# Routing choices kept in SBUF from the routing stage to the last stage, and four send buffers loaded ahead

**Profiler page.** One profiled execution on the slowest core, in us unless ns is written; L12 is line 12 of the kernel. 1 busy time (PEld: TensorE's weight loads), 2 busy tenths in 40 slices (PEclk: granted clock), 3 DMA queues, 4 the chain that ended last, 5 costly groups with the idle time before them and its releaser, 6 DMA issues. The chain is left out here.

```text
span 3104.4 us, 48980 instructions
## 1 busy us (share of the span) xinstructions
PE 2429.8 (78%) x13688; PEld 1423.6 (46%) x13688; DVE 2171.4 (70%) x3983; ACT 1184.8 (38%) x2079; POOL 1563.5 (50%) x2146
## 2 busy tenths in 40 slices
PE   7887699999999999778876777776468880888644
PEld 4554244444344444256654655554245550755322
DVE  5777588778778788346661999999959990224544
ACT  2333166666666666645552222222111110531103
POOL 6777233333333333323330487788707775247762
PEclk9888699999999999989997999888579995989777
DMA  4554623333333333132225011111024322964215
GB/s 132 182 169 149 160 79 110 99 95 108 92 106 104 93 110 89 37 99 81 81 68 198 27 41 41 41 41 37 31 78 139 105 62 77 362 222 141 63 35 163
DMA packets 294293, 321.82 MB, mean 104 GB/s; under 512 B 56675, under 2 KB 242009, under 8 KB 292054
## 3 DMA queue, kind: packets, MB, share of 16 engines
q1 hardware_dynamic: 272854, 285.47, 29.9%
q0 software_dynamic: 21248, 33.95, 3.5%
HBM read 220.37 MB, written 122.69 MB: 111 GB/s over the span
## 5 line engine op out<-in xcount | busy, mean ns | idle before, releaser
L788 DVE TENSOR_REDUCE att_neg<-att_ps_ring 128x1 f32<-128x512 f32 (+3 forms) x1216 | 745.4, 656 | 190.3 <-PE att_ps_ring L690 154.8
L757 ACT ACTIVATE att_probs<-att_ps_t 128x1024 f32<-128x1024 f32 (+3 forms) x768 | 582.4, 808 | 367.3 <-PE att_ps_t L707 362.5
L687 PE MATMUL att_ps_ring<-att_K,att_Q 96*128 96x512 bf16 (+3 forms) x1536 | 456.8, 339 | 31.6 <-DMA att_V<-v_aug 29.8
L707 PE MATMUL att_ps_t<-att_Q,att_K 99*128 99x512 bf16 (+3 forms) x1536 | 359.0, 329 | 18.9 <-issue 11.3
L721 PE MATMUL att_ps_o<-att_probs,att_V 128*32 128x512 f32 (+3 forms) x3072 | 331.6, 504 | 1.7 <-POOL att_probs L664 1.0
L663 POOL TENSOR_TENSOR att_beat<-att_idle 128x1 f32<-128x1 f32 x512 | 100.6, 196 | 416.7 <-ACT att_probs L757 416.3
L687 PEld LDWEIGHTS att_ps_ring<-att_K,att_Q 96*128 96x128 bf16 x1536 | 146.7, 99 | 340.0 <-DVE att_neg L788 225.1
L1309 POOL TENSOR_TENSOR ax_pv<-ax_v,ax_pr 128x2048 f32<-128x2048 f32 x60 | 221.0, 3683 | 14.8 <-DVE ax_o L1576 12.5
L1796 POOL DMA_INDIRECT slots_x<-rt_to_send,rt_to_slot x160 | 188.1, 1176 | 50.7 <-issue 50.7
L664 POOL TENSOR_SCALAR_AFFINE_SELECT att_probs<-att_probs 128x256 f32<-128x256 f32 x512 | 208.8, 408 | 0.2
L690 PE MATMUL att_ps_ring<-att_mask_q,att_identb 128*128 128x128 bf16 x1024 | 206.3, 226 | 0.0
(11 more groups left out here) (251 smaller groups left out, 4636.8 us busy)
## 6 DMA issues: line engine op xcount, KB each, us to landing
q_parts<-qkv_parts SPq DMA_DIRECT2D x64, 384.0 KB, 3.6
att_Q<-q_parts SPq DMA_DIRECT2D x192, 128.0 KB, 2.7
att_K<-q_parts SPq DMA_DIRECT2D x192, 128.0 KB, 2.7
v_aug<-qkv_va SPq DMA_DIRECT2D x16, 1024.0 KB, 6.6
att_V<-v_aug SPq DMA_DIRECT2D x32, 512.0 KB, 4.5
att_inv_wide<-inv_d SPq DMA_DIRECT2D x32, 512.0 KB
ex_wgu<-fn_expert_gate_up_w_dram SPq DMA_DIRECT2D x64, 256.0 KB, 4.1
qkv_xin<-in_L_attn_x_dram SPq DMA_DIRECT2D x16, 512.0 KB, 6.7
```

The source lines that it names most:

```text
L687: mm = pe.matmul(bank[:, at * w:(at + 1) * w], Q[s.slot][0:KROWS, j, i * P:(i + 1) * P], K[s.slot][0:KROWS, j, HALF * c:HALF * c + w], sta ...
L707: mm = pe.matmul(ps_t[:, hp, x, 0:w], K[s.slot][0:KROWS + SPLITS, j, kt * P:(kt + 1) * P], Q[s.slot][0:KROWS + SPLITS, j, q0:q0 + w], star ...
L757: act.activation(probs[:, a % BUFS, 2 * hp:2 * hp + 2, 0:w], ps_t[:, hp, :, 0:w], ACT.Exp, scale=SCALE).then_inc(exp_done, 1)
L788: dve.tensor_reduce(neg[:, c, :].rearrange("p (j i) -> p j i", i=KT)[:, heads.start:heads.stop, i], bank[:, 0:len(heads) * w].rearrange("p ...
```

**Timings so far.**

| what | value |
|---|---|
| time, median of 3 | 3102.75 us (3100.82 to 3103.5) |
| profiled execution | 3105.84 us |
| its span | 3104.4 us |
| mean granted TensorE clock | 0.884 |
| PE busy | 2429.8 us (78%) |
| DVE busy | 2171.4 us (70%) |
| ACT busy | 1184.8 us (38%) |
| POOL busy | 1563.5 us (50%) |

**Computes.**

```python
logits = x @ gate_w                      # 8192 tokens, 64 experts
probs = softmax(logits)
w, idx = top_k(probs, 8)                 # w normalised to sum 1
e_flat, w_flat = idx.reshape(-1), w.reshape(-1)
pos = ...                                # how many earlier choices took this expert
slot = minimum(pos, 128)                 # capacity 128 per expert
buf = zeros((64, 129, 256)).at[e_flat, slot].set(x[tok])
out_e = expert_mlp(buf)
y = where(pos < 128, out_e[e_flat, slot] * w_flat, 0).sum over the 8 choices
return y + shared_expert(x) * sigmoid(x @ shared_gate_w)
```

**Patch.** Slots and weights of all 16 half batches get one SBUF tensor each, which lives from routing to finish. VectorE writes them there, and GpSimd and VectorE read them there; the stores to and loads from DRAM are gone, and so are the copies of slots and weights inside finish. GpSimd loads the rows to send into four buffers, the first four before its first send and then one after each send. GpSimd's bodies of both stages and VectorE's body of routing are unrolled over the 16 half batches (`each_half`) instead of looped.

```diff
+class Choices:
+
+    def __init__(self, m):
+        self.slots = m.sb("slots", [P, 2 * B * (JK + 1)], I32)
+        self.weights = m.sb("weights", [P, 2 * B * JK])
+
+    def slot(self, n, lo, hi):
+        return self.slots[:, n * (JK + 1) + lo:n * (JK + 1) + hi]
+
+    def least(self, n):
+        return self.slots[0:1, n * (JK + 1) + JK:(n + 1) * (JK + 1)]
+
+    def weight(self, n, lo=0, hi=JK):
+        return self.weights[:, n * JK + lo:n * JK + hi]
+
+
+def each_half(body):
+
+    for n in range(2 * B):
+        body(Half(n // 2, n % 2), n < 2 * B - 1)
...
 # routing, SyncE
-            def store(s):
-                slots, weights = slot_ds[s.uses, s.slot], weight_ds[s.uses, s.slot]
-                sp.wait_ge(found, WEIGHT * (s.n + 1))
-                sp.dma_start(slots, slot_i[s.slot][:, :]).then_inc(slot_out[s.slot], 16)
-                sp.dma_start(weights, weight[s.slot][:, :]).then_inc(slot_out[s.slot], 16)
...
 # routing, GpSimd
-            def fetch(s):
-                pool.wait_ge(slot_out[s.slot], 32 * (s.uses + 1))
-                carry(2 * s.n - 1)
-                pool.dma_start(to_slot[s.slot][:, :], slot_ds[s.uses, s.slot]).then_inc(send_in[s.slot], 16)
-                pool.dma_start(to_send[s.slot][:, :, :], xs[s.uses, s.slot]).then_inc(send_in[s.slot], 16)
-
-            def send(s, after):
-                pool.wait_ge(send_in[s.slot], 32 * (s.uses + 1))
-                carry(after)
-                least = pool.value_load(to_slot[s.slot][0:1, JK:JK + 1], min_val=0, max_val=N)
+            def fetch(n):
+                pool.dma_start(to_send[n % SENDS][:, :, :], xs[n // 2, n % 2]).then_inc(send_in[n % SENDS], 16)
+
+            def send(s):
+                pool.wait_ge(send_in[s.n % SENDS], 16 * (s.n // SENDS + 1))
+                pool.wait_ge(found, WEIGHT * s.n + SLOT)
+                carry(s.n)
+                least = pool.value_load(choices.least(s.n), min_val=0, max_val=N)
 
                 with pool.If(least < CAP):
                     for i in range(JK):
 
                         pool.indirect_dma_start(
-                            slots_x, bass.IndirectOffsetOnAxis(ap=to_slot[s.slot][:, i:i + 1], axis=0),
-                            to_send[s.slot][:, i // TOPK, :], None, bounds_check=E * CAP - 1, oob_is_err=False).then_inc(landed[s.slot], 16)
+                            slots_x, bass.IndirectOffsetOnAxis(ap=choices.slot(s.n, i, i + 1), axis=0),
+                            to_send[s.n % SENDS][:, i // TOPK, :], None, bounds_check=E * CAP - 1, oob_is_err=False).then_inc(landed[s.slot], 16)
                     pool.wait_ge(landed[s.slot], 16 * JK * (s.uses + 1))
                 pool.sem_inc(sent, 1)
 
-            fetch(Half(0, 0))
+            for n in range(SENDS):
+                fetch(n)
 
             def body(s, more):
-                if more:
-                    fetch(s.plus(1))
-                send(s, 2 * s.n + 2 if more else 2 * s.n + 1)
-
-            halves(pool, B, body)
+                send(s)
+                if s.n + SENDS < 2 * B:
+                    fetch(s.n + SENDS)
+
+            each_half(body)
...
 # routing, VectorE (find)
-                at_least(dve, slot_out[s.slot], 32 * s.uses)
...
-                dve.tensor_copy(slot_i[s.slot][:, 0:JK], slot_f[:, :]).then_inc(found, 1)
+                dve.tensor_copy(choices.slot(s.n, 0, JK), slot_f[:, :]).then_inc(found, 1)
...
-            halves(dve, B, body)
+            each_half(body)
...
 # finish, SyncE and GpSimd
-            sp.dma_start(slots[:, :, :], slot_d.rearrange("n p k -> p n k")).then_inc(slots_in, 16)
-            sp.dma_start(weights[:, :, :], weight_d.rearrange("n p k -> p n k")).then_inc(slots_in, 16)
...
                 with pool.If(least < CAP):
-                    pool.tensor_copy(slot_i[f.slot][:, :], slots[:, f.n, 0:JK]).then_inc(slot_set, 1)
-                    pool.wait_ge(slot_set, f.n + 1)
...
-            halves(pool, B, body)
+            each_half(body)
...
 # finish, VectorE
-                    if part == 0:
-                        dve.tensor_copy(weight[f.slot][:, :], weights[:, f.n, :]).then_inc(weight_set, 1)
-                        dve.wait_ge(weight_set, f.n + 1)
-                        dve.memset(pulse[:, :], 0.0)
```

More of the change, by code:

```diff
@@ L1636, in number, with phase_route @@
     return s.n if isinstance(s.n, int) else N
-def phase_route(nc, x_att, gate_w, shared_gate_w, held, c_ident, c_before, c_expert, slots_x, base_d, slot_d, weight_d):
+def phase_route(nc, x_att, gate_w, shared_gate_w, held, c_ident, c_before, c_expert, slots_x, base_d, choices):
     xs = x_att.rearrange("(b u j p) c -> b u p j c", u=2, j=JT, p=P)
     bases = base_d.rearrange("(b u j p) c -> b u p j c", u=2, j=JT, p=P)
-    slot_ds = slot_d.rearrange("(b u) p k -> b u p k", u=2)
-    weight_ds = weight_d.rearrange("(b u) p k -> b u p k", u=2)
+    SENDS = 4
     FAR = 1 << 20
@@ L1685, in phase_route @@
         ex_sum, ex_inv = m.sb("ex_sum", [P, JT]), m.sb("ex_inv", [P, JT])
[L1686 to L1689, removed]
+        to_send = [m.sb(f"to_send{u}", [P, JT, C]) for u in range(SENDS)]
         beat, idle = m.sb("beat", [P, 1]), m.sb("idle", [P, 1])
@@ L1710, in phase_route @@
         res_in, base_out = m.sem("res_in"), m.sem("base_out")
-        slot_out = m.sems("slot_out", 2)
-        send_in = m.sems("send_in", 2)
+        send_in = m.sems("send_in", SENDS)
         landed = m.sems("landed", 2)
@@ L1757, in body @@
                     load(s.plus(2))
-                if number(s) > 0:
-                    store(s.plus(-1))
             halves(sp, B, body)
-            store(Half(B - 1, 1))
             store_base(B - 1)
@@ L1975, in find @@
                 dve.tensor_tensor(place[:, :, :], ps_c[:, :, 0:E], first_slot[:, :].unsqueeze(1).to_broadcast([P, JT, E]), ALU.add).then_inc(found, 1)
-                at_least(dve, slot_out[s.slot], 32 * s.uses)
-                dve.tensor_reduce(slot_i[s.slot][:, JK:JK + 1], ps_c[:, 0, E:2 * E], AX.X, ALU.min).then_inc(found, 1)
+                dve.tensor_reduce(choices.slot(s.n, JK, JK + 1), ps_c[:, 0, E:2 * E], AX.X, ALU.min).then_inc(found, 1)
                 dve.wait_ge(found, at + PLACE)
@@ L1995, in find @@
                 dve.wait_ge(found, at + SHARE)
-                dve.tensor_tensor(weight[s.slot][:, :], share[:, :, :].rearrange("p j k -> p (j k)"), kept[:, :], ALU.mult).then_inc(found, 1)
+                dve.tensor_tensor(choices.weight(s.n), share[:, :, :].rearrange("p j k -> p (j k)"), kept[:, :], ALU.mult).then_inc(found, 1)
             def inner(b, f):
@@ L2183, in _, with phase_finish @@
             laps(dve, body)
-def phase_finish(nc, x_att, shared_gate_w, held, c_ident, slots_y, slot_d, weight_d, base_d, out):
+def phase_finish(nc, x_att, shared_gate_w, held, c_ident, slots_y, choices, base_d, out):
     xs = x_att.rearrange("(b u j p) c -> b u p j c", u=2, j=JT, p=P)
@@ L2220, in phase_finish @@
         acc = [m.sb(f"acc{u}", [P, JT, C]) for u in range(BUFS)]
[L2221 to L2224, removed]
         got = [m.sb(f"got{u}", [P, JK, C]) for u in range(2)]
@@ L2246, in phase_finish @@
         base_out = m.sem("base_out")
-        slots_in = m.sem("slots_in")
-        slot_set, weight_set = m.sem("slot_set"), m.sem("weight_set")
         acc_in = m.sems("acc_in", BUFS)
@@ L2324, in carry @@
                 pool.tensor_tensor(beat[:, :], idle[:, :], idle[:, :], ALU.add).then_inc(beats, 1)
-            pool.wait_ge(slots_in, 32)
             carry(0)
@@ L2341, in body @@
             def body(f, more):
-                least = pool.value_load(slots[0:1, f.n, JK:JK + 1], min_val=0, max_val=N)
+                least = pool.value_load(choices.least(f.n), min_val=0, max_val=N)
                 with pool.If(least < CAP):
-                    pool.tensor_copy(slot_i[f.slot][:, :], slots[:, f.n, 0:JK]).then_inc(slot_set, 1)
-                    pool.wait_ge(slot_set, f.n + 1)
                     carry(f.n + 1)
@@ L2350, in body @@
                             got[f.slot][:, i, :], None, slots_y,
-                            bass.IndirectOffsetOnAxis(ap=slot_i[f.slot][:, i:i + 1], axis=0),
+                            bass.IndirectOffsetOnAxis(ap=choices.slot(f.n, i, i + 1), axis=0),
                             bounds_check=E * CAP - 1, oob_is_err=False).then_inc(got_in[f.slot], 16)
@@ L2465, in _ @@
             dve.wait_ge(preset, 6)
-            dve.wait_ge(slots_in, 32)
             def inner(s, f):
@@ L2495, in fetched_rows @@
                 dve.memset(pulse[:, :], 0.0)
-                return dve.value_load(slots[0:1, f.n, JK:JK + 1], min_val=0, max_val=N)
+                return dve.value_load(choices.least(f.n), min_val=0, max_val=N)
             def add_rows(f, part, parts, least):
                 with dve.If(least < CAP):
-                    if part == 0:
-                        dve.tensor_copy(weight[f.slot][:, :], weights[:, f.n, :]).then_inc(weight_set, 1)
```

(11 more changed lines are left out.)

**Forecast.** The prediction took GpSimd to set the end of the routing stage, and summed 3102.75 - 22 - 4 - 15 + 3 - 2 = 3062.75 us. It forecast 3062 us, range 3050 to 3078, with faster at 94%.

**Outcome.** The edit saved 1.1% of the run time.

The changed kernel takes 3071.28 us (median of 4 runs, 3068.23 to 3075.8) against 3103.12 us for the kernel before (4 runs, 3100.82 to 3111.58). The ratio is 0.9889 with an interval of 0.9875 to 0.9902: 1.1% faster, or 31.8 us between the medians.

What follows compares the result with a forecast made beforehand.

Steps and rivals of the forecast that it cites:

- The first send starts sooner: Routing stage, GpSimd: half batch 0 is sent at once, not behind the fetch of half batch 1; about 22 us saved.
- The empty half batches get shorter: End of routing, GpSimd: eleven half batches with nothing to send drop from 3.4 us each to 22 us together; 15 us saved.
- Sends beside a busy VectorE cost 3 us: Routing stage: all of the last send now runs beside a busy VectorE; estimated loss 3 us.
- Between two sends: Routing stage, GpSimd: two fetch issues, a beat and a wait shrink to one fetch issue; 1 us, four times, 4 us saved.
- The last stage: Finish, paced by GpSimd's gathers: a 0.2 us copy and its wait go, five times, 2 us; slot and weight loads don't bind.
- The slower case: Routing: unrolled halves stall on instructions on VectorE and GpSimd, 3 us per half on VectorE; kernel 3110 us; slower given 3%.

**Why the prediction was right, and where a term was wrong.**

**The forecast and its size.** I forecast 3062 us, 3050 to 3078; it is 3071.28, inside the range and 9 us above the centre. The main cause of the gain is what I named: GpSimd sets the end of the routing stage, and the change starts its sends sooner and shortens its empty half batches. Of the profiled execution's 36.5 us, 32.4 lie in that stage: 20.8 from the earlier first transfer and 17.6 from the empty half batches, less 4.8 that the sends take longer and 1.3 in the handover to the experts.

That the size came out so near is partly luck, as misses in both directions cancelled. The sum gave 40 us and the profiled pair of executions stands 36.4 us apart (3105.84 and 3069.48). The start of the sends, the held transfers, the changes between sends and the landing of the last, the handover and the experts stage came out 10.0 us worse than the sum had them. The empty half batches and the last stage came out 3.8 us better, and the stages ahead of routing, which the change leaves as they were, happened to be 2.7 us shorter. The medians differ by 31.8 us, less than the profiled pair; executions of one kernel spread over 8 to 11 us here.

**The first send starts sooner: right.** I put 22 us on the first send no longer waiting for the next half batch's slots to be copied through DRAM; it was 20.8. With only that wait put back into the changed kernel, for the next half batch's find, the first transfer came 17.0 us later and the stage took 10.9 us more. With only the order changed in the kernel before, slots still through DRAM, the first transfer came 12.7 us earlier, the stage took 9.7 us less and the kernel 3095.6 us against 3106.4. So most of the earlier start is order. The remaining 8.1 us are put down to keeping the slots in SBUF by subtraction: with SBUF and two buffers instead of four the first transfer came as early, 40.5 us into the stage, and the unrolling was not tried alone.

**The empty half batches get shorter: right, a little undersized.** I expected 15 us and it was 17.6 (37.1 to 19.5). I had counted 0.55 us for the missing slot copy and about 1.3 us of waiting for each half batch. The trace of the kernel before has 6.9 us of waits for the rows' load in this stretch, in six of the half batches: 0.6 us each and not 1.3; the other 7.7 us of idle time before its beats lie between GpSimd's own steps. With two buffers instead of four the stretch took 29.7 us, 9.8 us of it waits for the rows' load, and the kernel took 3083.0 us: loading rows ahead that nobody will send is 10.2 of the 17.6 us.

**Sends beside a busy VectorE cost 3 us: the step that failed.** I took 3 us for the last send, because all of it would now run beside a busy VectorE, and nothing for the other four. The last send did cost that, its transfers being busy 36.7 us instead of 33.8 with four held instead of two, though not on that premise: VectorE's last operation that holds a transfer ended at 2559.7 us and the send's last transfer at 2574.6. The other four cost 3.9 us more as well (154.2 to 158.0), so the term was 6.7 us. The reason is that an indirect transfer that GpSimd issues while VectorE works on one of its two 2.29 us tensor-tensor operations of 128x2048 is held until that operation ends, and takes 2 to 3 us instead of 0.97. In the first four sends there are as good as equally many held transfers, 24 before and 23 now, but more of them came at an operation's start: where the two streams fall against each other decides that, and I had left it out. With all sends moved behind VectorE's work the 160 transfers were busy 155.7 us, none over 1.10 us. The Trainium skill, page "SBUF — State Buffer", section "SBUF: two separate sides", says that of a VectorE operation with two SBUF inputs and a GpSimd operation that reads SBUF, the one that starts first gets the port pair that the two share for its whole instruction, and that the other blocks meanwhile. By that rule both tensor-tensor operations hold a transfer that starts after them and a reduction of one input doesn't; the trace agrees, as every long transfer starts inside one of the two and ends 0.84 to 0.86 us after it, and the fifteen that run beside the 2.29 us reduction alone take at most 0.97 us.

**Between two sends: half of what I took.** I took 4 us for four changes; they went from 20.5 to 18.2 us, 2.3 us. Two of them went to 3.6 and 3.8 us, and two stayed at 5.4, one because a beat, a small addition on GpSimd that usually takes 0.19 us, took 2.34 us, the other because GpSimd waited 3.52 us for the last transfer's landing where the other changes have 2.0 to 2.3. One of the two tensor-tensor operations ran during that wait and ended 0.3 us before it did; whether it caused it is open.

**The last stage: right.** I put 2 us on the copies that are gone from between the gathers; the stage is 3.2 us shorter in the profiled execution, 2.7 of it up to the last gather's start. The loads of slots and weights at its start weren't binding, and taking them away brought the first gather only 0.5 us nearer to the stage's start (16.1 to 15.6 us).

**Terms that the sum lacked.** The experts stage takes 129.1 us in the changed kernel and 129.1 to 129.5 in every variant of it, and 127.3 and 127.1 in the kernel before and its variant with another order: 2 us that I had not counted. The handover from routing to experts shows the same split, 7.7 to 7.9 us against 6.5. No run isolates the cause of either; both stay open. Every variant of the changed kernel keeps its unrolled bodies, so these are not ruled out.

**The slower case did not come.** Unrolled bodies could have stalled VectorE and GpSimd on their instructions, with a kernel of 3110 us. VectorE's finds kept a pace of 16.7 us for a half batch (249.9/15) where it was 16.8 (252.6/15). On GpSimd two gaps of 2.9 and 2.2 us near the end of the empty half batches have no release in the profile; such stalls may be there, but no run tests it, and the stretch got shorter all the same.

**What to carry to other kernels.**

Find the engine that ends a stage last and look at what precedes its first unit of real work: here a prefetch for the next unit, put ahead of the current one, held everything up, and turning the two round gave a ratio of 0.9968, under a third of the gain, without any new buffer. Units that may be empty can be short enough to wait for their loads: four buffers instead of two took 10.2 us off the eleven empty half batches here and 1.8 us off the five full ones. Where operations of one engine hold those of another, count the holds and their length over the whole overlap (27 holds of 1.4 us here), and expect that an earlier start is partly given back: 17.0 us of start were worth 10.9 us of stage.

**What the runs showed of the hardware that was not expected.**

VectorE's two tensor-tensor operations of 2.29 us delay not only a transfer's issue but GpSimd's own small operations. In the changed kernel one beat, an addition of 128x1 that usually takes 0.19 us, starts together with such an operation and ends 0.05 us after it (2474.56 and 2474.51 us):

```profile
2472.22 2.34 POOL L1788 TENSOR_TENSOR rt_beat<-rt_idle 128x1 f32<-128x1 f32 x1
2472.22 2.29 DVE L1961 TENSOR_TENSOR rt_onehot<-rt_expert,rt_idx_f 128x2048 f32<-128x2048 f32 x1
```

With only the order of the first send changed in the kernel before, six beats took 0.74 to 2.15 us, and in the kernel before one took 1.67; each ended 0.04 to 0.06 us after such an operation.

Twenty-seven held transfers in the changed kernel, out of 160, cost 39 us in all (194.7 against 155.7 us), a fifth of the time that GpSimd spends on them. A transfer that starts before the operation is not held: 19 overlap one in this way and take at most 1.27 us.

In the changed kernel two empty half batches have gaps of 2.9 and 2.2 us before their next instruction for which the profile shows no release. They come back at the same two places of the program with only the first send delayed (1.9 and 2.2 us) and with all sends moved behind the last find (2.7 and 3.2 us), while with two buffers no gap without a release exceeds 1.3 us. What they are stays open.
